# Attention: the values' products of a group of four heads in two pieces in place of four, and another timetable for the small steps

**Profiler page.** How to read it: one execution, slowest core, us unless ns; L and a number is a source line. 1 busy time by engine, 2 the same in 40 slices (tenths; PEclk the granted TensorE clock), 3 DMA queues, 4 the chain that set the end, 5 groups by cost and what they waited for, 6 DMA issues and landing times. The chain is left out here.

```text
span 2028.4 us, 34094 instructions
## 1 busy us (share of the span) xinstructions
PE 1843.8 (91%) x12221; PEld 1309.3 (65%) x12221; DVE 1284.1 (63%) x3959; ACT 1010.1 (50%) x1810; POOL 867.7 (43%) x1329
## 2 busy tenths in 40 slices
PE   5999999977999999999999848899999999999996
PEld 3666666652444444444444327798889998889985
DVE  3566666646887778887878866655555555455553
ACT  1455555532666666666666624444554445444440
POOL 2455555544444434444444421354444444444531
PEclk9999999976999999999999958899999999999997
DMA  2266666674545444445454320243333333332366
GB/s 69 83 211 210 209 210 210 210 247 148 134 126 157 138 132 131 137 139 147 125 145 137 97 96 12 37 88 68 71 66 63 66 67 75 64 84 42 48 164 215
DMA packets 181696, 247.41 MB, mean 122 GB/s; under 512 B 29197, under 2 KB 144406, under 8 KB 175383
## 3 DMA queue, kind: packets, MB, share of 16 engines
q1 hardware_dynamic: 155604, 210.74, 33.8%
q0 software_dynamic: 24576, 33.57, 10.1%
q10 hardware_dynamic: 1348, 0.93, 0.1%
HBM read 127.20 MB, written 117.44 MB: 121 GB/s over the span
## 5 line engine op out<-in xcount | busy, mean ns | idle before, releaser
L1171 DVE CUSTOM_DVE_ANT_0 sums_seen<-s_ps,future 128x512 bf16<-128x512 f32 (+3 forms) x1024 | 449.2, 486 | 123.7 <-PE s_ps L936 122.2
L1130 ACT ACTIVATE prob<-s_ps 128x512 f32<-128x512 f32 x640 | 366.3, 599 | 245.2 <-PE s_ps L952 245.1
L1337 POOL TENSOR_SCALAR_AFFINE_SELECT prob<-prob 128x256 f32<-128x256 f32 (+1 forms) x640 | 230.3, 361 | 377.1 <-ACT prob L1130 368.5
L1549 PE MATMUL out_ps<-w_part,h_part 128*128 128x256 f32 x3072 | 368.8, 281 | 13.9 <-DVE out_part L1723 13.5
L1493 POOL DMA_INDIRECT acc<-out,rows x128 | 201.9, 1578 | 404.6 <-DVE out L1726 395.2
L1533 PE MATMUL h_ps<-exT_part,w_part 128*128 128x512 f32 x1536 | 364.1, 397 | 9.2 <-DVE exT_part L1676 9.2
L1549 PEld LDWEIGHTS out_ps<-w_part,h_part 128*128 128x128 f32 x3072 | 360.7, 191 | 15.8 <-DVE out_part L1723 15.2
L1601 ACT ACTIVATE h_raw<-h_ps,b 128x512 f32<-128x512 f32 x256 | 176.5, 690 | 324.9 <-issue 213.4
L1533 PEld LDWEIGHTS h_ps<-exT_part,w_part 128*128 128x128 f32 x1536 | 290.1, 191 | 72.1 <-DVE exT_part L1676 9.8
L1700 DVE TENSOR_TENSOR h_part<-h_raw,h_part 128x512 fp32r<-128x512 f32 x256 | 176.5, 692 | 186.0 <-ACT h_part L1601 185.5
L936 PE MATMUL s_ps<-k_stack,q_stack 96*128 96x512 bf16 (+3 forms) x1024 | 252.9, 309 | 17.7 <-PEq L298 10.0
(11 more groups left out here) (196 smaller groups left out, 2358.6 us busy)
## 6 DMA issues: line engine op xcount, KB each, us to landing
qk_dram<-qk_parts SPq DMA_DIRECT2D x64, 384.0 KB, 3.4
q_stack<-qk_dram SPq DMA_DIRECT2D x32, 768.0 KB, 6.0
k_stack<-qk_dram SPq DMA_DIRECT2D x32, 768.0 KB, 8.4
qk_dram<-qk_parts SPq DMA_DIRECT2D x64, 256.0 KB, 3.4
v_dram<-v_out SPq DMA_DIRECT2D x16, 1024.0 KB, 5.9
v<-v_dram SPq DMA_DIRECT2D x16, 1024.0 KB, 5.7
w_raw<-in_W SPq DMA_DIRECT2D x16, 1024.0 KB, 6.0
x_in<-in_x SPq DMA_DIRECT2D x16, 512.0 KB, 6.7
```

Of the source, the lines that this page charges most:

```text
L1130: nc.scalar.activation(prob[:, j % SLOTS, f, :], s2_ps[:, (j * FILLS + f) % 2, :], ACT.Exp, scale=DK ** -0.5).then_inc(s.e_done, 1)
L1171: last = nc.vector.tensor_tensor_reduce(spare[2 * bank + n][:, 0:size], s1_ps[:, bank, col:col + size], keep.future[:, N - size:N], 1.0, M ...
L1337: nc.gpsimd.affine_select(out=block, in_=block, compare_op=ALU.is_ge, fill=0.0, base=0, pattern=[[0, len(cols)], [1, P]][2 - len(block.sha ...
L1549: mm = pe.matmul(out_ps[:, i % 2, 0:C], h1[g % 2][a][:, f, i * P:(i + 1) * P], w2[c][:, f, :], start=(f == 0 and j == 0), stop=(f == FB - ...
```

**Starting point.**

| | us |
|---|---|
| median of 3 runs | 2027.61 (2022.87 to 2029.29) |
| profiled execution: its time, its span | 2030.19, 2028.4 |
| TensorE busy | 1843.8 (91%) |
| VectorE busy | 1284.1 (63%) |
| ScalarE busy | 1010.1 (50%) |
| GpSimd busy | 867.7 (43%) |
| values' matmuls (L966), 2048 of them, busy | 191.8 |
| score matmuls (L936, L952), 1024 each, busy | 252.9 and 245.2 |

**Task.**

```python
t = t + _L1_attn_ref(_ln_t(t), w_qkv, b_qkv, w_out, b_out)
t = t + _L1_ffn_ref(_ln_t(t), Wg, W1, b1, W2, b2)

def _L1_attn_ref(x, w_qkv, b_qkv, w_out, b_out):      # x: (16, 512, 256)
    qkv = x @ w_qkv + b_qkv
    qkv = qkv.reshape(B, T, H, 3 * dk).transpose(0, 2, 1, 3)
    q, k, v = jnp.split(qkv, 3, axis=-1)
    scores = jnp.einsum('bhqd,bhkd->bhqk', q, k) * scale
    scores = jnp.where(causal, scores, -jnp.inf)
    attn_w = jax.nn.softmax(scores, axis=-1)
    attn = jnp.einsum('bhqk,bhkd->bhqd', attn_w, v)
    attn = attn.transpose(0, 2, 1, 3).reshape(B, T, C)
    return attn @ w_out + b_out
```

**Patch.** The values' products of a group of heads stood behind four fills, one key block each. Now key blocks 0 and 1 stand behind one fill, (0, 3), and key blocks 2 and 3 behind another, (1, 2). The small steps on the two images behind stand at other fills. Neither the instructions nor their operands change; their order on the engines does.

```diff
-    PV_BESIDE = {(0, 2): 0, (0, 4): 2, (1, 1): 1, (1, 3): 3}
+    PV_BESIDE = {(0, 3): (0, 1), (1, 2): (2, 3)}
...
-    TURN_ATTENDED, READ_ATTENDED = ((3, 2), (3, 4)), ((3, 3), (4, 0))
-    BACK = ((4, 1), (4, 4), (5, 3), (6, 0))
-    RESIDUAL = ((5, 0), (6, 1), (5, 2), (5, 4), (6, 3), (7, 1), (7, 3))
-    NORM = ((0, 1), (0, 3), (1, 0), (1, 2))
-    TURN_NORMED, READ_NORMED = ((1, 3), (2, 0)), ((1, 4), (2, 1))
-    GATE_PRODUCT, READ_GATES, TURN_GATES, EXP_GATES = (2, 2), (2, 3), (3, 0), (3, 2)
-    GATES = ((3, 1), (3, 3), (3, 4), (4, 0))
+    TURN_ATTENDED, READ_ATTENDED = ((4, 0), (4, 3)), ((4, 1), (4, 4))
+    BACK = ((5, 1), (5, 3), (6, 1), (6, 3))
+    RESIDUAL = ((5, 4), (6, 4), (6, 1), (6, 2), (7, 1), (7, 2), (7, 3))
+    NORM = ((0, 3), (0, 4), (1, 0), (1, 1))
+    TURN_NORMED, READ_NORMED = ((1, 2), (2, 0)), ((1, 3), (2, 1))
+    GATE_PRODUCT, READ_GATES, TURN_GATES, EXP_GATES = (2, 3), (2, 4), (3, 1), (3, 3)
+    GATES = ((3, 2), (3, 4), (4, 0), (4, 1))
...
                     if (j % 2, f) in PV_BESIDE:
-                        if j >= 2:
-                            values(b, slot, turn, j // 2 - 1, PV_BESIDE[j % 2, f])
-                        elif past(b, 1):
-                            values(b - 1, 1 - slot, turn - 1 + slot, QUADS - 1, PV_BESIDE[j % 2, f])
+                        for kb in PV_BESIDE[j % 2, f]:
+                            if j >= 2:
+                                values(b, slot, turn, j // 2 - 1, kb)
+                            elif b >= 1:
+                                values(b - 1, 1 - slot, turn - 1 + slot, QUADS - 1, kb)
```

**Forecast.** TensorE was taken to bound the attention stage: 29 us from joining plus 14 us from the small steps make 43 us, about half given back, leaving 21 us. Forecast 2007 us, range 1990 to 2026.

**After the run.** The kernel now needs 0.83% less time.

| | before | after |
|---|---|---|
| median | 2027.61 us | 2009.20 us (2005.94 to 2015.16, 7 runs) |
| ratio | | 0.9917, interval 0.9902 to 0.9933 |
| span of the profiled execution | 2028.4 us | 2007.4 us |
| from the first to the last score matmul for the exponential (start times) | 487.83 to 1156.13: 668.3 us | 485.71 to 1135.55: 649.8 us |

By the medians the kernel is 18.4 us faster. The two profiled executions lie 21.0 us apart: 18.5 us of that in the loop of the attention stage, 2.1 us ahead of it, where the diff changes nothing, and 0.4 us behind it (872.3 us before, 871.9 after).

A forecast was written before the change was run, and what follows sets the result against it.

The forecast's parts named there:

- TensorE sets the pace, so its savings shorten the stage: Attention stage: TensorE, busy 48.03 of 52 us, limits; its savings shorten the stage until VectorE, 8.8 us left, limits.
- Joining saves 29 us of TensorE's time: Values' products in the attention stage: 63 groups with two joints each, 126 x 0.23 = 29 us saved.
- About half of the whole sum is given back: Attention stage: longer bursts give VectorE and ScalarE no new bank; about half of 43 us lost, leaving 21 us.
- The small steps give 14 us: Small steps of older images: more fills between producer and reader; largest wait 2.2 us in 102, or 14 over 666.
- The way to the other side: Bursts starve VectorE and ScalarE 0.64 us more each: 40 us lost against 29 gained, about 2038 us; slower 0.14.

**Why the prediction came out near the time, and which of its steps were wrong.**

The forecast was 2007 us; measured were 2009.2. The number was near, but not by the sum that led to it. The main cause of the gain is the new timetable of the small steps: with it alone, the values still in four pieces, the kernel took 2006.5 us, 20.1 less than the kernel before in the same series. Joining the values' pieces, the term that weighed most in the forecast, earned nothing: alone it gave 2028.5 us, against 2026.6 before in the same series.

**TensorE sets the pace, so its savings shorten the stage.** Half true. It was the busiest engine (48.03 of 52 us in mid-attention), but VectorE had only 8.8 us of slack in these 52, and that in the mean. A saving counts where TensorE, and nothing behind it, is late.

**Joining saves 29 us of TensorE's time.** The size was right: in the traces the values' products take 18.3 us less and the entries into them 10.4 us less.
**About half of the whole sum is given back.** This is the step that failed: the forecast took half of what the joints and the small steps save together as lost to the longer rows of values. Of the joints' gain not half but all went, and of the small steps' about a third. With the joining alone, it went in good part at the small steps, where TensorE's waits grew from 32.8 to 45.2 us in 560. With the small steps moved it went at the banks of scores. With a row of values of 1.64 us in place of 1.00, VectorE's longest wait for a bank of scores grew from 1.3 to 2.4 us:

```profile
DVE sums_seen L1171 <- PE s_ps L936: 106.5, 144, 1.3
```

before, and after:

```profile
DVE sums_seen L1172 <- PE s_ps L936: 103.2, 96, 2.4
```

The total is the same, in fewer and longer pieces. Behind a row of values TensorE then runs through its scores at 0.22 us each until VectorE's three banks are full, and waits there, as here after the change:

```profile
846.41 0.86 PE L966 MATMUL o_ps<-prob,v 128*32 128x256 f32 x16
...
848.82 0.38 PE L936 MATMUL s_ps<-k_stack,q_stack 96*128 96x256 bf16 x2 [0.49 <-DVE mx L1172]
...
849.75 0.39 PE L936 MATMUL s_ps<-k_stack,q_stack 96*128 96x512 bf16 x1 [0.33 <-DVE mx L1172]
```

That VectorE is what takes the gain back there was shown by relieving it, with the small steps moved: where it takes its row maxima over 128 columns only, two pieces were 16.8 us faster than four (1982.2 against 1999.0 us), and without the relief 2.7 us slower. The Trainium skill, "Trainium Kernel Development and Optimization", section "Best Practices", warns that "TensorE tiling speeds up compute but not PSUM evacuation"; the runs agree in kind: what TensorE saved on its tiled products came through, as these 16.8 us, only once VectorE emptied its PSUM banks sooner. ScalarE's two banks take a share too (45.2 us above the usual distance ahead of its scores with the relief, 32.3 without), which no run took away.

**The small steps give 14 us.** Too small. The forecast read one wait, 2.2 us in 102, and left the others out, 3.8 us in the same 102. There were five of them, 32.8 us in 560, and they shrank to 6.0 in the changed kernel and to 7.4 with the small steps alone, some 30 us over the loop of 668 us. Of these, about two thirds reached the end: 20.1 us with the small steps alone. What was cured is a distance: a reader on TensorE stood one fill behind the ScalarE or VectorE step that feeds it, as the projection at (4, 1) behind the read at (4, 0), and waited 0.7 us for it with all scores queued behind. At two or three fills the input is there, or nearly: of the 6.0 us left in 560, 2.4 belong to a projection two fills behind its writer, 0.2 us at a time, and 3.6 to the turning of the normed tokens, still one fill behind the norm. Moving only the steps on the attended values earned 10.9 us, with 16.7 us of waits left. Whether the other half works through TensorE's waits alone is open, as it also ends a wait of ScalarE for GpSimd of 13.8 us in 560.

**The way to the other side: longer rows of values starve the banks of VectorE and ScalarE, 40 us lost, 2038 us.** Its mechanism was real and was given too little weight: joining alone came out at 2028.5 us, slower if anything. It cost about what it saved, some 29 us, and not 40.

So two errors cancelled, by luck: the joints were taken as a gain and were none, and the small steps were taken at 14 us before anything was given back, where they brought 20.1 net.

**What to carry to other kernels.**

In a pipeline in which every engine walks the same timetable, add up all of the busiest engine's waits at side steps, and move each reader two or three slots behind its writer: here 30 us of such waits were worth 20.1 us, without any change in the work. Before joining pieces of work on that engine to save switches, ask whether the engines that it feeds have banks for the longer gap; a saving of some 29 us was worth nothing until the one behind was relieved, and then 16.8 us. When a change has two parts, run each alone: here the joining was idle, and the time of both together gave no hint of it.

**What was not expected of the hardware.**

Short waits in the loop were at times followed by a fall of the clock. In the kernel with four pieces at two fills (the two pieces of each fill apart, one ahead of its scores and one behind them), TensorE waits three times for VectorE between 860 and 863 us:

```profile
860.88 0.38 PE L936 MATMUL s_ps<-k_stack,q_stack 96*128 96x256 bf16 x2 [0.49 <-DVE mx L1174]
...
861.80 0.39 PE L936 MATMUL s_ps<-k_stack,q_stack 96*128 96x512 bf16 x1 [0.33 <-DVE mx L1174]
...
862.75 0.39 PE L936 MATMUL s_ps<-k_stack,q_stack 96*128 96x512 bf16 x1 [0.34 <-DVE mx L1174]
...
863.76 1.94 PE L966 MATMUL o_ps<-prob,v 128*32 128x512 f32 x8
```

and the granted clock (the third column from the right) goes to its lower level, 1.2 GHz, just as the values begin, and back to 2.4 GHz some 3 us later:

```profile
860.00:862.00 2.00, 1.18 (x8) 0.43 (x6) 2.00 (x15) 2.00 (x4) 0.81 (x2) 1.00 0.02 2
862.00:864.00 2.00, 1.58 (x11) 0.53 (x13) 2.00 (x12) 1.30 (x3) 1.65 (x4) 0.93 0.03 2
864.00:866.00 2.00, 2.00 (x10) 0.13 (x2) 1.29 (x6) 0.00 (x0) 0.93 (x4) 0.50 0.69 227
866.00:868.00 2.00, 2.00 (x16) 0.71 (x15) 0.16 (x1) 1.08 (x2) 0.41 (x1) 0.71 1.01 285
868.00:870.00 2.00, 2.00 (x20) 1.04 (x18) 1.93 (x10) 1.94 (x4) 1.11 (x4) 1.00 1.03 270
```

The piece of values takes 1.94 us in place of 1.07. This comes back eight times in the loop. The waits alone are not its cause: the same three waits stand in the loop 14 times, in this kernel and in the changed one alike, and the clock falls behind them eight times here and twice there. What else decides is open.
